# The up projection as seven products per pair of output tiles, with one weight ring signed in place

**Profiler page.** One profiled execution on the slowest core, in us unless ns is written; L12 is line 12 of the kernel. 1 busy time (PEld: TensorE's weight loads), 2 busy tenths in 40 slices (PEclk: granted clock), 3 DMA queues, 4 the chain that ended last, 5 costly groups with the idle time before them and its releaser, 6 DMA issues.

```text
span 2578.0 us, 30979 instructions; the slowest of 8 cores (2551.0 to 2578.0 us)
## 1 busy us (share of the span) xinstructions
PE 2533.7 (98%) x12160; PEld 1165.3 (45%) x12160; DVE 635.6 (25%) x1001; ACT 540.7 (21%) x581; POOL 93.8 (4%) x182
## 2 busy tenths in 40 slices
PE   4999999999999999999999999999999999999998
PEld 2545544444444444444444444444444444444443
DVE  4667645101221221020110453011221120202022
ACT  2333335212222222233332243100000000000000
POOL 0000000000000000000000000000000000000000
PEclk8889999999999999999999999999999999999999
DMA  9648154536777776889998971512222223453433
GB/s 212 154 150 213 50 89 100 117 72 139 150 152 155 150 152 145 183 179 210 199 194 196 211 133 62 104 61 77 74 79 77 74 79 99 120 145 106 135 110 107
DMA packets 105982, 336.03 MB, mean 130 GB/s; under 512 B 12144, under 2 KB 28528, under 8 KB 100464
## 3 DMA queue, kind: packets, MB, share of 16 engines
q1 hardware_dynamic: 79776, 228.63, 28.1%
q0 software_dynamic: 25344, 104.87, 27.3%
q10 hardware_dynamic: 720, 0.57, 0.1%
HBM read 342.40 MB, written 96.47 MB: 170 GB/s over the span
## 4 chain that ended last, share of the span: by engine, by line
PE 97%; DMA 2%; DVE 0%; issue 0%; POOL 0%; DVEq 0%; POOLq 0%; SPq 0%
PE psc L333 43%; PE psc L381 34%; PE psc L409 9%; PE ps_v L301 5%; PE ps_k L291 5%; DMA big<-wv_cm 1%; PE ps_tr L260 1%; PE psc L353 1%; PE psc L358 1%; PE ps_kv L274 0%; DMA big<-x_own 0%; DVE big L539 0%; DVE big L551 0%; DVE bn L430 0%; DVE big L545 0%
## 5 line engine op out<-in xcount | busy, mean ns | idle before, releaser
L333 PE MATMUL psc<-big,wring 128*128 128x512 bf16 x5120 | 1111.1, 379 | 0.0
L381 PE MATMUL psc<-wring,big 128*128 128x512 bf16 x4096 | 884.4, 379 | 0.0
L333 PEld LDWEIGHTS psc<-big,wring 128*128 128x128 bf16 x5120 | 500.8, 98 | 603.6
L381 PEld LDWEIGHTS psc<-wring,big 128*128 128x128 bf16 x4096 | 400.8, 98 | 483.3
L521 DVE TENSOR_SCALAR big<-psc,uscb 128x512 bf16<-128x512 f32 x256 | 180.4, 746 | 917.8 <-PE psc L333 917.8
L644 ACT ACTIVATE wring<-raw_slab 128x2048 bf16<-128x2048 bf16 x128 | 244.5, 1910 | 584.4 <-PE psc L333 314.6
L409 PE MATMUL psc<-big 128*128 128x512 bf16 x1024 | 221.3, 379 | 0.0
L539 DVE TENSOR_TENSOR big<-psc,big 128x512 f32<-128x512 f32 x64 | 39.7, 683 | 687.8 <-PE psc L381 687.8
L409 PEld LDWEIGHTS psc<-big 128*128 128x128 bf16 x1024 | 100.2, 98 | 120.8
L291 PE MATMUL ps_k<-big 128*128 128x512 bf16 x512 | 130.5, 413 | 8.0 <-DMA big<-wk_cm 5.2
L301 PE MATMUL ps_v<-big 128*128 128x512 bf16 x512 | 131.4, 415 | 3.2 <-DMA big<-wv_cm 3.2
(11 more groups left out here) (47 smaller groups left out, 610.9 us busy)
## 6 DMA issues: line engine op xcount, KB each, us to landing
sgnS<-wring SPq DMA_DIRECT2D x128, 512.0 KB, 3.5
wring<-sgnS SPq DMA_DIRECT2D x128, 512.0 KB, 3.7
raw_slab<-up_pre POOLq DMA_DIRECT2D x64, 512.0 KB, 7.8
raw_slab<-dn_pre POOLq DMA_DIRECT2D x64, 512.0 KB, 9.8
big<-x_own SPq DMA_DIRECT2D x16, 1024.0 KB, 8.4
wring<-wq_pre POOLq DMA_DIRECT2D x32, 512.0 KB, 11.1
big<-x_oth SPq DMA_DIRECT2D x16, 1024.0 KB, 6.1
big<-wo_pre POOLq DMA_DIRECT2D x8, 2048.0 KB, 18.6
```

What stands on the lines that cost most here:

```text
L333: mm = e.matmul(RING[c][(u % 2) * 2 + b][:, :], wring[g % NW][:, dc * 128:(dc + 1) * 128], xnT[c][:, dc * CT + b * 512:dc * CT + (b + 1) * ...
L381: mm = e.matmul(banks[t][:, :], h[:, col:col + 128], wring[g % NW][:, jj * 512:(jj + 1) * 512], start=(j == 0), stop=(j == HC - 1))
```

**Starting point.**

- time, median of 3 runs (lowest to highest): 2684.26 us (2560.0 to 2832.95)
- the profiled execution: its time: 2579.65 us
- the profiled execution: span of the slowest core: 2578.0 us
- spans of the 8 cores: 2551.0 to 2578.0 us
- chain of waits that ended last, PE's share: 97%
- PE busy (matmul): 2533.7 us, 98%
- DVE (VectorE) busy: 635.6 us, 25%
- ACT (ScalarE) busy: 540.7 us, 21%
- POOL (GpSimd) busy: 93.8 us, 4%
- HBM read, written: 342.40 MB, 96.47 MB

**Reference program.**

```
q, k, v = xn @ Wq.T + bq, xn @ Wk.T + bk, xn @ Wv.T + bv       # 16 query heads, 4 k/v heads of 128
sq, sk  = elu(q) + 1, elu(k) + 1
kv      = einsum('bhsd,bhse->bhde', sk, v)                      # sum over the whole sequence
attn    = einsum('bhsd,bhde->bhse', sq, kv) / (sq . sum_s(sk) + 1e-6)
s       = attn @ Wo.T
hidden  = relu((xn @ sign(up_weight).T) * up_scale)             # up_weight 8192 x 2048
ffn     = (hidden @ sign(down_weight).T) * down_scale * output_scale
y       = x + s * silu(ffn)
```

**Change tried.** Two up tiles (256 features) and 1024 tokens are seen as a 2x2 by 2x2 block product: tokens in two halves of 512, the contraction in two halves of 8 blocks (A11, A21, A12, A22 of the activations, B11, B21, B12, B22 of the signed weights). Instead of eight block products of 8 matmuls each, seven are formed (Strassen's scheme) from sums and differences of the blocks. VectorE makes five activation blocks once for each chunk, two of them in place, and five weight blocks of 128x1024 for each pair, and puts the products together with four sums from PSUM; ScalarE copies the first product out and applies the four ReLUs. Pairs alternate between two sets of three PSUM banks. The six signed and four raw weight tiles become one ring of eight, signed in place by ScalarE. Signed up tiles are no longer stored: in the second chunk they are loaded as float, cast and signed again. Signed down tiles are stored and loaded as before. Of a chunk's 64 hidden tiles, 20 go to DRAM and come back for the down projection. The order of up tiles is rotated by 44 on the host, and the Wo sums now use eight banks; no up unit stands any longer between the query units and Wo.

```diff
+NW = 8
-NW = 6
-NR = 4
+NPAIR = HC // 2
+NSPILL = 20
+NLOC = HC - NSPILL
+SHIFT = HC - NSPILL
...
+        xc = [at(32 + 8 * i, 8192, BF16) for i in range(3)]
+        wc = [at(56 + 2 * i, 2048, BF16) for i in range(8)]
+        t1 = [at(72 + 4 * i, 2048, F32) for i in range(2)]
+        t2 = [at(74 + 4 * i, 2048, F32) for i in range(2)]
+
+        def loc_kb(c, k):
+            if c == 0:
+                return 80 + 2 * k
+            if k < 16:
+                return 2 * k
+            return 80 + 2 * (k - 16) if k < 36 else 152 + 2 * (k - 36)
+
+        def hid_up(c, i):
+            return at(loc_kb(c, i if i < NLOC else i - NLOC), 2048, BF16)
+
+        def hid_dn(c, j):
+            if j < SHIFT:
+                return hid_up(c, j + NSPILL)
+            return at(32 + 2 * (j - SHIFT), 2048, BF16)
+
+        hid_back = [at(32 + 8 * i, 8192, BF16) for i in range(NSPILL // 4)]
+
...
+        UPB = [[BANKS[c][0:3], BANKS[c][3:6]] for c in range(2)]
+        DNB = [[[BANKS[c][k] for k in (6, 7, 0, 1)], BANKS[c][2:6]] for c in range(2)]
 
...
+            def up_pair(c, n):
+                N = c * NPAIR + n
+                g = c * UNITS + U0 + 2 * n
+                bank_b, bank_e, bank_f = UPB[c][n % 2]
+                w1, w2 = wring[g % NW], wring[(g + 1) % NW]
+                x = xnT[c]
+
+                def product(bank, weights, w_col, acts, start_col, step, first):
+                    for dc in range(8):
+                        mm = e.matmul(bank[:, :],
+                                      weights[:, w_col + dc * 128:w_col + (dc + 1) * 128],
+                                      acts[:, start_col + dc * step:start_col + dc * step + 512],
+                                      start=(first and dc == 0), stop=(dc == 7),
+                                      skip_group_check=True)
+                    mm.then_inc(mp_s, 1)
+
+                def combo(k):
+                    return wc[(5 * N + k) % 8]
+
+                if n == 0:
+                    e.wait_ge(xc_s, 5 * (c + 1))
+                    e.wait_ge(wev_s, 32 * c + 27)
+                elif n == 1:
+                    e.wait_ge(wev_s, 32 * c + 30)
+                else:
+                    e.wait_ge(c11_s, N - 1)
+                e.wait_ge(sgn_s, signs_before(g) + 2)
+                product(bank_b, w1, 0, xc[1], 0, 512, True)
+                if n >= 2:
+                    e.wait_ge(c22_s, N - 1)
+                product(bank_e, w2, 1024, xc[2], 0, 512, True)
+                if n >= 2:
+                    e.wait_ge(et_s, N - 1)
+                e.wait_ge(wc_s, 5 * N + 1)
+                product(bank_f, combo(0), 0, xc[0], 0, 512, True)
+                e.wait_ge(wc_s, 5 * N + 2)
+                e.wait_ge(cp_s, N + 1)
+                product(bank_b, combo(1), 0, x, 8 * CT + 512, CT, False)
+                e.wait_ge(wc_s, 5 * N + 3)
+                e.wait_ge(e1_s, N + 1)
+                product(bank_e, combo(2), 0, x, 0, CT, False)
+                e.wait_ge(wc_s, 5 * N + 4)
+                e.wait_ge(relu_s, 4 * N + 1)
+                product(bank_b, combo(3), 0, x, 8 * CT, CT, False)
+                e.wait_ge(wc_s, 5 * N + 5)
+                e.wait_ge(relu_s, 4 * N + 2)
+                product(bank_e, combo(4), 0, x, 512, CT, False)
 
...
+            def wo_part(c, m, h0, h1):
+                nb, t = m // TT, m % TT
+                if m % TT == 0 and h0 == 0:
+                    e.wait_ge(wo_in[nb % 2], 16 * (c * 2 + nb // 2 + 1))
+                if m >= 8 and h0 == 0:
+                    e.wait_ge(wev_s, c * 32 + m - 7)
+                elif m in (2, 3) and h0 == 0:
+                    e.wait_ge(rq_s, 2 * H * (c + 1))
+                    e.wait_ge(eq_s, 2 * H * (c + 1))
+                for h in range(h0, h1):
+                    mm = e.matmul(BANKS[c][m % 8][:, :],
+                                  attn_t[:, h * CT + t * 128:h * CT + (t + 1) * 128],
+                                  wo_sl[c][nb % 2][:, h * 512:(h + 1) * 512],
+                                  start=(h == 0), stop=(h == H - 1), skip_group_check=True)
+                if h1 == H:
+                    mm.then_inc(wops_s, 1)
+
...
+                e.wait_ge(attn_s, 2 * H * (c + 1) - 2)
+                wo_part(c, 0, 0, H - 1)
                 attn_tail(c, H - 1)
-                ring_unit(c, U0 + 1)
-                for nb in range(NP):
-                    e.wait_ge(wo_in[nb % 2], 16 * (c * 2 + nb // 2 + 1))
-                    for t in range(TT):
-                        m = nb * TT + t
-                        if m == 0:
-                            e.wait_ge(attn_s, 2 * H * (c + 1))
-                            e.wait_ge(lnn_s, 2 * H * (c + 1))
-                        elif m >= 4:
-                            e.wait_ge(wev_s, c * 32 + m - 3)
-                        for h in range(H):
-                            mm = e.matmul(AUX[c][m % 4][:, :],
-                                          attn_t[:, h * CT + t * 128:h * CT + (t + 1) * 128],
-                                          wo_sl[nb % 2][:, h * 512:(h + 1) * 512],
-                                          start=(h == 0), stop=(h == H - 1))
-                        mm.then_inc(wops_s, 1)
-                for u in range(U0 + 2, D0):
-                    ring_unit(c, u)
+                wo_part(c, 1, 0, H - 1)
+                e.wait_ge(attn_s, 2 * H * (c + 1))
+                e.wait_ge(lnn_s, 2 * H * (c + 1))
+                wo_part(c, 0, H - 1, H)
+                wo_part(c, 1, H - 1, H)
+                for m in range(2, NP * TT):
+                    wo_part(c, m, 0, H)
+                for n in range(NPAIR):
+                    up_pair(c, n)
...
-            def relu(c, u):
-                j = u - U0
-                e.wait_ge(unit_s, c * UNITS + u + 1)
-                if c == 1 and j == 0:
-                    for k in range(8):
-                        e.wait_ge(y_out[k], 16 * NP)
-                if j == 16:
-                    for k in range(4):
-                        e.wait_ge(s_out[k], 16 * 8 * (c + 1))
-                for b in range(TB):
-                    e.tensor_scalar(hid(c, j)[:, b * 512:(b + 1) * 512],
-                                    RING[c][(u % 2) * 2 + b][:, :], usc[:, j:j + 1], 0.0,
-                                    ALU.mult, ALU.max).then_inc(relu_s, 1)
+            def act_combos(c):
+                v = xnT[c].rearrange("p (d t) -> p d t", d=DC)
+                a11, a21 = v[:, 0:8, 0:512], v[:, 0:8, 512:1024]
+                a12, a22 = v[:, 8:16, 0:512], v[:, 8:16, 512:1024]
+                mix = [b.rearrange("p (d t) -> p d t", d=8) for b in xc]
+                e.wait_ge(unit_s, c * (H + HC) + H)
+                e.tensor_tensor(mix[0], a11, a22, ALU.add).then_inc(xc_s, 1)
+                e.tensor_tensor(mix[1], a21, a22, ALU.add).then_inc(xc_s, 1)
+                e.tensor_tensor(mix[2], a11, a12, ALU.add).then_inc(xc_s, 1)
+                e.wait_ge(xc_s, 5 * c + 3)
+                e.tensor_tensor(a12, a12, a22, ALU.subtract).then_inc(xc_s, 1)
+                e.tensor_tensor(a21, a21, a11, ALU.subtract).then_inc(xc_s, 1)
+
+            def weight_combos(c, n):
+                N = c * NPAIR + n
+                g = c * UNITS + U0 + 2 * n
+                w1, w2 = wring[g % NW], wring[(g + 1) % NW]
+                b11, b21 = w1[:, 0:1024], w1[:, 1024:2048]
+                b12, b22 = w2[:, 0:1024], w2[:, 1024:2048]
+                e.wait_ge(sgn_s, signs_before(g) + 2)
+
+                def combo(k, x, y, op):
+                    old = 5 * N + k - 8
+                    if old >= 0:
+                        e.wait_ge(mp_s, 7 * (old // 5) + 3 + old % 5)
+                    e.tensor_tensor(wc[(5 * N + k) % 8], x, y, op).then_inc(wc_s, 1)
+
+                combo(0, b11, b22, ALU.add)
+                combo(1, b21, b11, ALU.subtract)
+                combo(2, b12, b22, ALU.subtract)
+                combo(3, b21, b22, ALU.add)
+                combo(4, b11, b12, ALU.add)
+
+            def up_sums(c, n):
+                N = c * NPAIR + n
+                bank_b, bank_e, bank_f = UPB[c][n % 2]
+                v1, v2 = t1[n % 2], t2[n % 2]
+                e.wait_ge(mp_s, 7 * N + 2)
+                e.wait_ge(cp_s, N + 1)
+                e.tensor_tensor(v1, bank_e[:, :], v1, ALU.add).then_inc(e1_s, 1)
+                e.wait_ge(mp_s, 7 * N + 3)
+                e.wait_ge(e1_s, N + 1)
+                e.tensor_tensor(v1, bank_f[:, :], v1, ALU.subtract).then_inc(et_s, 1)
+                if n + 1 < NPAIR:
+                    weight_combos(c, n + 1)
+                e.wait_ge(mp_s, 7 * N + 6)
+                e.wait_ge(et_s, N + 1)
+                if N >= 2:
+                    e.wait_ge(relu_s, 4 * (N - 2) + 3)
+                e.tensor_tensor(v2, bank_b[:, :], v1, ALU.add).then_inc(c11_s, 1)
+                e.wait_ge(mp_s, 7 * N + 7)
+                e.wait_ge(c11_s, N + 1)
```

(232 more changed lines are left out.)

161 lines of the change are left out of this document (68 added, 93 removed).

**Estimate beforehand.** TensorE was taken to bound the kernel where the change acts, the chain being 97% PE. From 2578 us, 111 us of matmuls go and 8 us for transitions and waits are added: about 2476 us, range 2445 to 2575.

**Outcome.** The kernel now needs 3.8% less time.

| | before | after |
|---|---|---|
| time, median (lowest to highest) | 2622.13 us (2559.38 to 2832.95) | 2469.6 us (2456.08 to 2591.97) |
| ratio, with 95% interval | | 0.9622 [0.9516, 0.9728] |
| span of the slowest core, profiled | 2578.0 us | 2455.3 us |
| spans of all cores, profiled | 2551.0 to 2578.0 us | 2451.0 to 2455.3 us |
| DVE busy | 635.6 us, 25% | 844.1 us, 34% |

The kernel is 3.8% faster. The medians count executions in which the cores of one die ran slower, with a lower granted clock; the ratio leaves these out. The page of the kernel after, its costliest groups and its DMA issues, in the lines that answer to the earlier trace rows: L361 are query units, L376 the products of the up projection, L777 the signs, L631 the weight sums, L645 to L658 the PSUM sums.

What follows compares the result with a forecast made beforehand.

Steps and rivals of the forecast that it cites:

- 111 us: Up projection, both chunks: 56 matmuls instead of 64 per pair remove 512 at 0.216 us from the chain, 111 us.
- The side work: Up phase: added VectorE and ScalarE work must fit under 12.1 us for each pair, and both fit.
- 9.5 us: VectorE, each pair: four PSUM sums 2.7 us plus five weight sums 6.8 us, together 9.5 us.
- 1.4 us each: VectorE weight sums of 128x1024: at most twice the 683 ns of the 512-column sum, 1.4 us each.
- 7.3 us: ScalarE, each pair: one copy and four ReLUs at 0.7 us each, two signs at 1.91 us, 7.3 us.
- at least 1 us before the product that needs it: Up phase: VectorE and ScalarE results, in their order, each come at least 1 us before the product using them.
- 8 us for transitions and waits between products: Whole kernel: a charge of 8 us added for transitions and for waits between products.
- The base: Whole kernel before: 2578 us, from which 111 us were subtracted and to which 8 us were added.
- The other side: Up phase: late weight loads hold ScalarE's sign, then a ReLU; 14.7 us a pair, end near 2640 us; slower: 0.05.
- 75% DMA share: Chunk 0 before: DMA engines 75% busy with weight loads and sign stores; the up tiles' stores go.

**Why the prediction was right.**

**The main cause: fewer matmuls on the only engine that limits the kernel.** Seven products of 8 matmuls for each pair of up tiles instead of 64 matmuls remove 512 in all, and TensorE runs them at 0.216 us each with no gap. The prediction said 111 us; the up phase shrank from 442.03 to 386.77 us in each chunk, 110.5 us. Proof that it is the count alone: the kernel before with 56 matmuls for two tiles and nothing else changed (the last two of the 16 contraction blocks left out) lost the same 55.3 us in each chunk (stretch from first query unit to end of up: 677.2 to 621.9 us), and the lowest time fell from 2558.3 to 2448.5 us. New ring, new loads and spills neither added to the gain of the up phase nor took from it.

**The side work fits.** The prediction allowed VectorE 9.5 us in a pair of 12.1 us; it took 5.9 us (four PSUM sums at 0.69 us and 3.1 us for the five weight sums). The weight sums were bounded too high: at 1.4 us each, worked out from a float row of 512 columns, where a 128x1024 sum in bfloat16 takes 0.68 us and starts 0.60 us after the one ahead. A 16-bit column in SBUF costs about half of a float one here (683 ns for 1024 columns against 682 ns for 512 float columns, also in SBUF). The Trainium skill's page "VectorE: DVE Perf Modes" says so in its section on the perf-mode tier table: a `tensor_tensor` of bfloat16 in SBUF runs at twice the rate of a float one; this trace agrees. Nearly the whole of that bound would have fitted: with every weight sum made twice, VectorE was busy for 8.9 us a pair and the up phase stayed 386.77 us. ScalarE was put at 7.3 us and took 7.1 us. The prediction also said that each result comes at least 1 us before the product that needs it. That was a little too kind: the ReLUs before the sixth and the seventh product end 0.8 us before them.

**The term that was mis-sized: 8 us for transitions and waits between products.** It was 12.9 us, and of one kind. The two up units that used to fill TensorE while the last heads' attention was finished are gone, so the first Wo sum of each chunk waits 4.2 us, and behind the stop 1.6 and 2.8 us more go to matmuls at the lower clock. Between products, for which the 8 us were meant too, there are no waits. With the first Wo sums split by heads so that 28 matmuls run over the wait, the stretches were as short as the count of matmuls allows (621.9 us), and the lowest time fell from 2456.1 to 2442.7 us.

**The base was one disturbed core's, and the nearness of the number is in part luck.** The prediction subtracted from 2578 us, the slowest core of that profile, of which some 23 us were an opening at a granted clock of 0.81 (its first query unit starts at 328 us, at a median of 305 us on the cores without that loss, which ended at 2551 to 2557 us in the same execution). The measured terms close the sum: 2578.0 - 110.5 + 12.9 - 24.4 for the earlier end of the opening - 0.7 at the end = 2455.3 us, the span after. By windows of the same work the change is worth 97.6 us; by spans it looks like 122.7 us; the lowest times, 2559.4 and 2456.1 us, differ by 103.3 us, since the opening came out some 4 us shorter too (the cores' medians are 305 and 301 us), a term that the prediction did not have. The sum 2578 - 111 + 8 is 2475 and not 2476. Against the span after it is 20 us too high: 25 us too much for opening and end, 5 us too little for the transitions. That 2476 us lies only 6 us from the median of 2469.6 us is luck, since that median is the middle between executions of 2456.8 and 2482.4 us.

**The other side was a real danger, one that did not come.** The prediction's rival was late loads that hold ScalarE at its signs and so a ReLU and a product. With eight ring tiles PE never waited for ScalarE in the up phase. With six tiles and nothing else changed a pair took 16.2 to 16.3 instead of 12.1 us, and even the four cores of the less disturbed die took 2711 to 2762 us, slower than before the change. The loads of up tiles still landed in a median of 6.3 us; what was missing was one pair's time, 12 us, between freeing a slot and signing it. The prediction had also read 75% DMA share before from a window that ran 145 us into the down phase; the up phase of chunk 0 alone had 72%. With the change it had 54%, and that of chunk 1 rose from 25% to 51%: room was left in both.

**What to carry to other kernels.**

When one engine is 97% of the chain of waits and has no gaps, work taken from it can be worth its full duration, as it was here; the question is whether the new side work fits into the shorter period, in its order and not just in its sum. Check ring depth against the new period: free slot, load, sign and the results queued behind the sign must all fit. Look at what the removed or moved work was covering; a stop of TensorE of 4.2 us cost 5.9 and 7.0 us here, with the clock behind it. And take the base from a core whose opening was not disturbed, or compare windows of the same work.

**What the runs showed of the hardware.**

- The clock behind a stop. On core 5 of the run with six ring tiles TensorE stopped 31 times in the up phase of chunk 0, each time for a ReLU ahead of 16 matmuls. Behind the 11 stops of 3.5 to 4.6 us these took 4.9 to 6.5 us. Behind the 20 stops of 2.1 to 2.4 us they took 3.61 us, full speed, ten times and 5.30 us ten times, so the length of a short stop did not decide it; what did stays open. One of each, in pairs that follow each other:

```profile
1148.50 5.30 PE L376 MATMUL psc<-big 128*128 128x512 bf16 x16 [2.37 <-ACT big L799]
1164.63 3.61 PE L376 MATMUL psc<-big 128*128 128x512 bf16 x16 [2.20 <-ACT big L799]
```

- The opening of this program can lose 23 to 27 us on two cores of a die to a granted clock of 0.81, with other cores of the same die at 1.00 in the same 100 us: cores 2 and 3 of the kernel before, cores 0 and 1 of the run with doubled weight sums. It came to kernels with the same opening in one execution and not in another; its cause stays open. Spans of slowest cores then differ by over 20 us where the kernels do not.
- DMA engines at 95% without harm. In chunk 0's down phase of the changed kernel the stores of signed tiles landed in a median of 14.4 us (12.5 us in the same phase of the kernel before, at a DMA share of 89%) and ScalarE waited 206 us in all for down loads, yet PE had no gap there:

```profile
931.64:1373.67 442.03, 442.03 (x2050) 200.39 (x2048) 51.24 (x85) 132.51 (x91) 33.78 (x64) 1.00 0.95 218
```
